# Two-layer graph attention on one core: turning Prob through DRAM for three items in four, later loads early on, and a new order in the last slots

## The chip, the cores and the metric

The kernel runs on one core of a Trainium2 chip. The metric is the device time of one execution in microseconds, the median of several runs. The engines are TensorE (PE, with its weight loads as PEld), VectorE (DVE), ScalarE (ACT), GpSimd (POOL), and SyncE (SP), which here only issues DMAs.

## What is computed

Thirty-two graphs of 256 nodes with 256 features go through two layers of masked attention, each followed by a residual and a layer norm. Everything is float32.

```python
def layer(x, adj, Wq, Wk, Wv, Wo, bo, gamma, beta):
    sc = einsum('bld,bmd->blm', x @ Wq, x @ Wk) / sqrt(256)
    sc = where(adj == 0, -inf, sc)
    w = softmax(sc, axis=-1)
    y = x + einsum('blm,bmd->bld', w, x @ Wv) @ Wo + bo
    return (y - mean(y)) / sqrt(var(y) + 1e-5) * gamma + beta
x = layer(x, adj, *L0); out = layer(x, adj, *L1)
```

## The kernel before

An **item** is one graph in one layer: 64 items, numbered by their place in `item_order`. After the first ten, items with n % 4 of 2 and 3 are of layer 0, and those with n % 4 of 0 and 1 are of layer 1. Each engine has a program of its own, written out as `slot(0)` to `slot(63)`, and semaphores alone tie the programs together. Within an engine the order is as written; nothing reorders it.

In slot k TensorE projects h for a later item (`project_pair`), multiplies x by h and by the combined value weights (`scores_and_values`, 12 matmuls of 512 columns, L599), and ends with the attention average of item k - 2 (`average`, 12 matmuls of 256 columns, L486). The products are made with split operands: every operand exists as a high half, rounded by ScalarE, and a low half, the difference, made by VectorE or GpSimd. So three matmuls stand for one.

The average needs the softmax weights Prob transposed (`pt_hi`, `pt_lo`, one buffer each). There are two ways to get them:

- **By TensorE** (`turn`, L470): four 128x128 transposes into the PSUM bank `ps_pt`. ScalarE copies it to `pt_hi`, VectorE subtracts to get `pt_lo` (L851, one operand in PSUM).
- **By blocks**, for the items in `BY_BLOCKS` (even items from 8 to 56): VectorE turns 32x32 blocks in place into `p_blocks` (L978). SP writes that to DRAM (`p_bounce`, L433) and reads it back in four DMAs with the blocks exchanged into `p_mid`, which is the memory of `w_WvT` and `w_Wo` of layer 1 (L449). ScalarE makes `pt_hi` from it (L729) in slot k + 2, and GpSimd makes `pt_lo` (L1065) from `p_mid` and `pt_hi`, both in SBUF.

The output of layer 0 travels the same way: `x_mid` (on the memory of further weights), `blocks`, `bounce`, `xt_mid`. `mid_read(k)` gives the slot in which SP issues the four reads into `xt_mid`.

SP's program for a slot, in order: the next transposed x for layer 0 (`load_next_xt`), x and adjacency of the graph four further on, the bounce of a finished x_mid, the bounce of Prob, the output, the reads of `xt_mid`, the reads of `p_mid`. Each waits for its semaphore before the next is looked at, so a DMA that waits holds all that follow.

VectorE's slot runs: residual, mean and reciprocal (L916, L926, L896), `pt_lo`, blocks of x_mid, the mask from the adjacency (L999), low half of h, the two masked maxima (L902), centring (L879), `p_blocks`, low half of v. Through item 56 the sums stay in PSUM (`IN_PLACE`); from item 57 on, y and the centring read SBUF.

Item 59 (`EXTRA`) is turned one slot early into the bank `ps_h`, so that slot 60 averages two items.

Below, "slot 32" and so on name a slot of TensorE's program. In the trace of before slot 32 starts at 205.05 us, slot 33 at 210.59, slot 34 at 216.57 and slot 35 at 222.11.

## Time and profile before

| | us |
|---|---|
| median of 3 runs | 404.59 (404.56 to 405.04) |
| the profiled execution's own time | 405.08 |
| its span in the trace | 403.3 |
| TensorE busy | 386.6 (96%) |
| VectorE busy | 342.1 (85%) |
| GpSimd busy | 320.1 (79%) |
| ScalarE busy | 318.4 (79%) |

The span runs from the first instruction to the last; 1.78 us of the execution lie outside it. A busy time counts an instruction from its start to its modelled end, and on TensorE these overlap, so the distance from one start to the next is the price of a matmul, not its own length. A wait that is shorter than the overlap doesn't show as idle time.

### The profile page before, as it was taken

The numbers are of one execution on the slowest core, as the hardware profiler recorded it, in microseconds if no ns is written. First come the engines' busy times: TensorE is split into PE (matmuls) and PEld (weight loads), VectorE is DVE, ScalarE is ACT, GpSimd is POOL, SyncE is SP. The second block draws the span as 40 slices with busy tenths as digits, with TensorE's granted clock in tenths as the row PEclk, the third lists the DMA queues.
The fourth block names the chain that finished last, engine by engine and source line by source line (L and its number), as shares of the span: only waits on it lengthen the run. The fifth ranks groups of instructions, "written<-read, shape, count | busy, mean of one in ns | idle before, by whom it ended". The sixth has DMA issues, their size and how long they took to land. (4 is left out here: it accounts for less than half of the span.)

```text
span 403.3 us, 8346 instructions
## 1 busy us (share of the span) xinstructions
PE 386.6 (96%) x2206; PEld 337.9 (84%) x2206; DVE 342.1 (85%) x1229; ACT 318.4 (79%) x963; POOL 320.1 (79%) x286
## 2 busy tenths in 40 slices
PE   7999999698999999999999999999999999999982
PEld 7999998587888888888888888888888888887971
DVE  1578999498998979999898988989898988979897
ACT  3476887578898887879888887888888787868783
POOL 1556677688899888989989898988989888967852
PEclk9999999999999999999999999999999999999998
DMA  8990445556565646555656655566576343422122
GB/s 258 324 299 9 156 132 159 182 158 218 183 199 171 197 152 204 165 181 191 187 179 208 180 187 143 186 195 197 169 210 183 106 143 108 141 80 80 54 79 79
DMA packets 78975, 66.88 MB, mean 166 GB/s; under 512 B 6864, under 2 KB 71632, under 8 KB 78928
## 3 DMA queue, kind: packets, MB, share of 16 engines
q1 hardware_dynamic: 78928, 66.35, 52.4%
q8 instruction: 18, 0.29, 0.3%
q14 instruction: 29, 0.24, 0.2%
HBM read 42.99 MB, written 23.33 MB: 164 GB/s over the span
## 5 line engine op out<-in xcount | busy, mean ns | idle before, releaser
L791 ACT ACTIVATE prob<-ps_sv,neg_max 128x256 f32<-128x256 f32 x128 | 60.7, 474 | 53.0 <-DVE neg_max L902 53.0
L599 PE MATMUL ps_sv<-hc_hi,xt_lo 128*128 128x512 f32 x252 | 98.8, 392 | 0.0
L599 PE MATMUL ps_sv<-hc_lo,xt_hi 128*128 128x512 f32 x252 | 98.1, 389 | 0.0
L599 PE MATMUL ps_sv<-hc_hi,xt_hi 128*128 128x512 f32 x252 | 98.1, 389 | 0.0
L1103 POOL TENSOR_TENSOR rstd<-var_eps,minus_half 128x2 f32<-128x2 f32 x64 | 45.1, 704 | 32.3 <-DVE var_eps L868 32.0
L902 DVE CUSTOM_DVE_ANT_0 ps_sv<-ps_sv,mask 128x256 f32<-128x256 f32 x128 | 54.4, 426 | 18.2 <-PE ps_sv L599 17.6
L1059 POOL TENSOR_TENSOR xt_lo<-xt_in,xt_hi 128x512 fp32r<-128x512 f32 x31 | 40.4, 1304 | 23.1 <-ACT xt_hi L716 23.1
L754 ACT ACTIVATE normal<-centred,rstd 128x256 f32<-128x256 f32 x124 | 56.4, 510 | 2.0 <-issue 2.0
L599 PEld LDWEIGHTS ps_sv<-hc_hi,xt_lo 128*128 128x128 f32 x252 | 47.4, 188 | 10.0 <-DVE hc_lo L851 0.2
L599 PEld LDWEIGHTS ps_sv<-hc_hi,xt_hi 128*128 128x128 f32 x252 | 47.3, 188 | 10.0
L599 PEld LDWEIGHTS ps_sv<-hc_lo,xt_hi 128*128 128x128 f32 x252 | 47.4, 188 | 9.5
L851 DVE TENSOR_TENSOR v_lo<-ps_sv,v_hi 128x512 fp32r<-128x512 f32 x64 | 43.0, 672 | 13.8 <-ACT v_hi L798 13.8
L851 DVE TENSOR_TENSOR hc_lo<-ps_h,hc_hi 128x512 fp32r<-128x512 f32 x61 | 41.3, 677 | 8.7 <-ACT hc_hi L705 7.5
L798 ACT ACTIVATE v_hi<-ps_sv 128x256 fp32r<-128x256 f32 x128 | 48.5, 379 | 0.0
L1056 POOL TENSOR_TENSOR xt_lo<-xt_mid,xt_hi 128x512 fp32r<-128x512 f32 x32 | 41.4, 1293 | 5.5 <-ACT xt_hi L712 4.3
L541 PE MATMUL ps_h<-xt_hi,a_lo 128*128 128x512 f32 x102 | 42.4, 416 | 0.7 <-POOL xt_lo L1056 0.7
L1086 POOL TENSOR_TENSOR x_out<-normal,beta 128x512 f32<-128x512 f32 x30 | 39.0, 1299 | 4.4 <-ACT normal L754 4.2
L1097 POOL TENSOR_TENSOR x_bias<-x_in,bo 128x512 f32<-128x512 f32 x32 | 41.8, 1307 | 0.1
L486 PE MATMUL ps_o<-v_hi,pt_lo 128*128 128x256 f32 x128 | 36.9, 288 | 4.2 <-POOL pt_lo L1065 4.1
L541 PE MATMUL ps_h<-xt_lo,a_hi 128*128 128x512 f32 x102 | 40.3, 395 | 0.0
L541 PE MATMUL ps_h<-xt_hi,a_hi 128*128 128x512 f32 x102 | 40.0, 392 | 0.0
L705 ACT ACTIVATE hc_hi<-ps_h 128x512 fp32r<-128x512 f32 x61 | 36.5, 598 | 2.2 <-PE ps_h L486 2.0
(165 smaller groups left out, 1126.4 us busy)
## 6 DMA issues: line engine op xcount, KB each, us to landing
xt_in<-in_x_t_dram SPq DMA_DIRECT2D x32, 256.0 KB, 3.1
adj_in<-in_adj_dram SPq DMA_DIRECT2D x32, 256.0 KB, 4.5
x_in<-in_x_dram SPq DMA_DIRECT2D x32, 256.0 KB, 4.3
bounce<-blocks SPq DMA_DIRECT2D x32, 256.0 KB, 3.0
xt_mid<-bounce SPq DMA_DIRECT2D x128, 64.0 KB, 2.1
out_dram<-x_out SPq DMA_DIRECT2D x30, 256.0 KB, 2.5
p_bounce<-p_blocks SPq DMA_DIRECT2D x25, 256.0 KB, 2.1
w_WvT<-p_bounce SPq DMA_DIRECT2D x52, 64.0 KB, 2.0
```

Source lines behind the costliest of these rows:

```text
L541: last = nc.tensor.matmul(h_bank(it.n), a[it.layer][:, f, rows], xt[:, first:first + 2, f, :], start=(i == 0), stop=(i == len(terms) - 1))
L599: last = nc.tensor.matmul(ps_sv[it.n2][:, c, :, :], u[:, f, rows], h_and_c(w, k, f), start=(i == 0), stop=(i == len(terms) - 1))
L754: last = nc.scalar.activation(normal[it.n2][:, c, :], centred[it.n2][:, c, :], ACT.Identity, scale=rstd[it.n2][:, c:c + 1])
L791: last = nc.scalar.activation(prob[it.n2][:, c, :], ps_sv[it.n2][:, c, 0, :], ACT.Exp, scale=-1.0, bias=neg_max[it.n2][:, c:c + 1], accum_ ...
L798: last = nc.scalar.activation(v_hi[it.n3][:, c, :], ps_sv[it.n2][:, c, 1, :], ACT.Copy)
L851: nc.vector.tensor_tensor(dst, src, hi.bitcast(F32), ALU.subtract).then_inc(done, 1)
L902: nc.vector.tensor_tensor_reduce(out=ps_sv[it.n2][:, c, 0, :], in0=ps_sv[it.n2][:, c, 0, :], in1=mask[it.mask][:, c, :], scale=1.0, scalar ...
L1056: nc.gpsimd.tensor_tensor(by_block(xt_lo[it.n8]), of_blocks(xt_mid[it.b2]), by_block(xt_hi[it.n8]).bitcast(F32), ALU.subtract).then_inc(xt ...
L1059: nc.gpsimd.tensor_tensor(xt_lo[it.n8][:], xt_in[it.b4][:], xt_hi[it.n8][:].bitcast(F32), ALU.subtract).then_inc(xt_lo_done, 1)
L1086: nc.gpsimd.tensor_tensor(x_out[it.b2][:], normal[it.n2][:], per_row(beta[1]), ALU.add).then_inc(out_done, 1)
L1097: nc.gpsimd.tensor_tensor(x_bias[it.n4][:], src[:], per_row(bo[it.layer]), ALU.add).then_inc(x_bias_done, 1)
L1103: nc.gpsimd.tensor_tensor(rstd[it.n2][:], var_eps[it.n2][:], minus_half[:], ALU.pow).then_inc(rstd_done, 1)
```

## The change

More items go by blocks: to the even ones come n = 13, 17, ..., 49 (ten items), so that between 12 and 51 only items with n % 4 of 3 are still turned by TensorE. For n = 12, 16, ..., 48 (`LOW_ON_DVE`, ten items) `pt_lo` moves from GpSimd to VectorE, ahead of the mask in the slot. The loads of x and adjacency for graphs 8 to 11 and of transposed x for graphs 10 and 11 move back by two slots, the latter to the end of SP's slot. Each read of `xt_mid` moves one slot later where its due date set it. In slot 60 the transpose of item 59 stands between the two halves of scores and values instead of ahead of them; in slot 62 ScalarE normalises after `hc_hi` and `pt_hi`; in slot 63 the low half of v is made in two halves.

```diff
-    BY_BLOCKS = [k for k in range(8, 58) if k % 2 == 0]
+    BY_BLOCKS = [k for k in range(8, 58) if k % 2 == 0 or (k % 4 == 1 and 12 < k < 50)]
+    LOW_ON_DVE = [k for k in BY_BLOCKS if k % 4 == 0 and 12 <= k < 52]
...
+    def xt_load_slot(b):
+
+        return b + 2 if b in (6, 7) else POS[0, b]
+
+    def x_load_slot(b):
+
+        return POS[0, b] + (4 if b in (4, 5, 6, 7) else 2)
...
-        return [it for it in at(lambda j: max(block_slot(j), POS[1, ORDER[j][1]] - 7), k) if it.layer == 0]
+        return [it for it in at(lambda j: max(block_slot(j), POS[1, ORDER[j][1]] - 6), k) if it.layer == 0]
...
-                if k > 1 and it.layer == 0 and ORDER[k][1] + 4 < B:
-                    load_next_xt(it)
-                if old is not None and old.layer == 0 and ORDER[k - 2][1] + 4 < B:
+                it = item(k)
+                if k > 1 and k not in (8, 9):
+                    for old in freed_by(xt_load_slot, k):
+                        load_next_xt(old)
+                for old in freed_by(x_load_slot, k):
...
+                if k in (8, 9):
+                    for old in freed_by(xt_load_slot, k):
+                        load_next_xt(old)
...
+                    if k == EXTRA + 1 and c == 0:
+                        turn(item(EXTRA))
...
                 for old in normal_early(k):
-                    normalise(old)
+                    if old.n < EXTRA - 1:
+                        normalise(old)
...
+                for old in normal_early(k):
+                    if old.n >= EXTRA - 1:
+                        normalise(old)
...
+            def low_half_of_loaded_pt(it):
+
+                wait_items(dve, pt_hi_done, it)
+                nc.vector.tensor_tensor(by_block(pt_lo), of_blocks_2(p_mid[rank(it) % 2]), by_block(pt_hi).bitcast(F32),
+                                        ALU.subtract).then_inc(p_lo_dve_done, 1)
...
+                    if old.n in LOW_ON_DVE:
+                        low_half_of_loaded_pt(old)
...
+                if k == EXTRA + 1:
+                    low_half_of_pt(item(EXTRA))
...
                 if k == LAST:
+                    low_half_of_v(it, 0)
                     low_half_of_last(0)
+                    low_half_of_v(it, 1)
...
                 for old in turned(k):
-                    if by_blocks(old):
+                    if by_blocks(old) and old.n not in LOW_ON_DVE:
                         low_half_of_pt(old)
```

GpSimd in slots 34 and 35, before. `w_WvT1` in `pt_lo<-w_WvT1` is the loaded, turned Prob; `w_WqT0` and `w_WkT0` are x_mid buffers.

```order
L1059 TENSOR_TENSOR xt_lo<-xt_in2,xt_hi 128x512
L1065 TENSOR_TENSOR pt_lo<-w_WvT1,pt_hi 128x2x2x128
L1081 TENSOR_TENSOR w_WqT0<-normal0,beta0 128x512
L1103 TENSOR_TENSOR rstd1<-var_eps1,minus_half 128x2
L1097 TENSOR_TENSOR x_bias3<-x_in1,bo0 128x512
L1059 TENSOR_TENSOR xt_lo<-xt_in3,xt_hi 128x512
L1081 TENSOR_TENSOR w_WkT0<-normal1,beta0 128x512
```

The same place after:

```order
L1120 TENSOR_TENSOR xt_lo<-xt_in2,xt_hi 128x512
L1142 TENSOR_TENSOR w_WqT0<-normal0,beta0 128x512
L1164 TENSOR_TENSOR rstd1<-var_eps1,minus_half 128x2
L1158 TENSOR_TENSOR x_bias3<-x_in1,bo0 128x512
L1120 TENSOR_TENSOR xt_lo<-xt_in3,xt_hi 128x512
L1126 TENSOR_TENSOR pt_lo<-w_WvT1,pt_hi 128x2x2x128
L1142 TENSOR_TENSOR w_WkT0<-normal1,beta0 128x512
```

GpSimd's `pt_lo` of slot 34 (item 32) is gone, and one for item 33 stands in slot 35, ahead of the x_mid of that slot.

VectorE from the end of slot 33 through slot 34, before. `p_blocks` is Prob turned in blocks.

```order
L879 SCALAR_TENSOR_TENSOR centred0<-ps_o,neg_mean0,gamma0 128x256 x2
L851 TENSOR_TENSOR v_lo0<-ps_sv1,v_hi0 128x512
L916 SCALAR_TENSOR_TENSOR ps_xt,y_sum1<-ps_xt,row_inv1,x_bias3 128x256 x2
L926 TENSOR_SCALAR neg_mean1<-y_sum1 128x1 x2
L896 RECIPROCAL row_inv1<-row_sum1 128x2
L999 TENSOR_SCALAR mask4<-adj_in0 128x512
L851 TENSOR_TENSOR hc_lo<-ps_h,hc_hi 128x512
L902 ISA ps_sv0,neg_max0<-ps_sv0,mask4 128x256
```

The same place after:

```order
L927 SCALAR_TENSOR_TENSOR centred0<-ps_o,neg_mean0,gamma0 128x256 x2
L1039 STREAM_TRANSPOSE p_blocks<-prob1 128x4x4x32
L893 TENSOR_TENSOR v_lo0<-ps_sv1,v_hi0 128x512
L964 SCALAR_TENSOR_TENSOR ps_xt,y_sum1<-ps_xt,row_inv1,x_bias3 128x256 x2
L974 TENSOR_SCALAR neg_mean1<-y_sum1 128x1 x2
L944 RECIPROCAL row_inv1<-row_sum1 128x2
L909 TENSOR_TENSOR pt_lo<-w_Wo1,pt_hi 128x2x2x128
L1060 TENSOR_SCALAR mask4<-adj_in0 128x512
L893 TENSOR_TENSOR hc_lo<-ps_h,hc_hi 128x512
L950 ISA ps_sv0,neg_max0<-ps_sv0,mask4 128x256
```

Two instructions have come in ahead of the masked maxima: the blocks of item 33 and the low half of item 32.

SP from the read of `bounce2` (slot 6) through slot 8, before. `x_in`, `adj_in` and `xt_in` are loads for graphs four further on; `xt_mid` is layer 1's x.

```order
L443 DMA xt_mid0<-bounce2 32x4x128 x4
L365 DMA xt_in3<-in_x_t_dram 128x2x256
L365 DMA x_in1<-in_x_dram 128x2x256
L365 DMA adj_in1<-in_adj_dram 128x2x256
L427 DMA bounce3<-blocks1 128x512
L443 DMA xt_mid1<-bounce3 32x4x128 x4
L365 DMA x_in2<-in_x_dram 128x2x256
L365 DMA adj_in2<-in_adj_dram 128x2x256
L433 DMA p_bounce0<-p_blocks 128x512
L449 DMA w_WvT1<-p_bounce0 32x4x128 x4
```

The same place after:

```order
L472 DMA xt_mid0<-bounce2 32x4x128 x4
L456 DMA bounce3<-blocks1 128x512
L472 DMA xt_mid1<-bounce3 32x4x128 x4
L393 DMA x_in0<-in_x_dram 128x2x256
L393 DMA adj_in0<-in_adj_dram 128x2x256
L462 DMA p_bounce0<-p_blocks 128x512
L478 DMA w_WvT1<-p_bounce0 32x4x128 x4
L393 DMA xt_in2<-in_x_t_dram 128x2x256
L393 DMA x_in1<-in_x_dram 128x2x256
L393 DMA adj_in1<-in_adj_dram 128x2x256
L456 DMA bounce0<-blocks0 128x512
L393 DMA xt_in3<-in_x_t_dram 128x2x256
```

No load stands any more between the read of `bounce2` and that of `bounce3`, and the transposed x for graph 10 (`xt_in2`) now comes behind the reads of the turned Prob of item 8.

## Rows read from the trace of the kernel before

**Rows 1.** The page: TensorE's busy tenths in 40 slices of the span.
```profile
PE   7999999698999999999999999999999999999982
```

**Rows 2.** Timeline, TensorE, slots 32 to 34: start us, length us, line, tiles.
```profile
209.16 0.28 PE L486 MATMUL ps_o<-v_hi,pt_lo 128*128 128x256 f32 x1
...
210.59 0.60 PE L470 MATMUL ps_pt<-ident,prob 128*128 128x128 f32 x4
...
216.57 0.40 PE L541 MATMUL ps_h<-xt_hi,a_lo 128*128 128x512 f32 x1
```

**Rows 3.** Waits, whole span: total, times, longest.
```profile
PEld ps_o L486 <- POOL pt_lo L1065: 7.1, 7, 3.1
```

**Rows 4.** Timeline, weight loads that waited early and late; idle time in brackets.
```profile
73.25 0.19 PEld L541 LDWEIGHTS ps_h<-xt_hi,a_lo 128*128 128x128 f32 x1 [0.95 <-POOL xt_lo L1056]
80.35 0.19 PEld L486 LDWEIGHTS ps_o<-v_hi,pt_lo 128*128 128x128 f32 x1 [3.06 <-POOL pt_lo L1065]
93.14 0.19 PEld L486 LDWEIGHTS ps_o<-v_hi,pt_lo 128*128 128x128 f32 x1 [1.44 <-POOL pt_lo L1065]
336.57 0.19 PEld L486 LDWEIGHTS ps_o<-v_hi,pt_lo 128*128 128x128 f32 x1 [0.72 <-POOL pt_lo L1065]
```

**Rows 5.** Timeline, SP's issues in slots 7 and 8.
```profile
62.70 0.47 SPq L427 DMA_DIRECT2D bounce<-blocks  x1
...
69.96 0.47 SPq L433 DMA_DIRECT2D p_bounce<-p_blocks  x1
73.57 1.75 SPq L449 DMA_DIRECT2D w_WvT<-p_bounce  x4
```

**Rows 6.** Timeline, VectorE, end of slot 33 and slot 34.
```profile
216.73 0.69 DVE L851 TENSOR_TENSOR v_lo<-ps_sv,v_hi 128x512 fp32r<-128x512 f32 x1 [0.18 <-ACT v_hi L798]
217.34 0.48 DVE L916 SCALAR_TENSOR_TENSOR ps_xt<-ps_xt,row_inv,x_bias 128x256 f32<-128x256 f32 x1
...
218.53 0.41 DVE L999 TENSOR_SCALAR mask<-adj_in 128x512 bf16<-128x512 int32 x1
...
219.66 0.42 DVE L902 CUSTOM_DVE_ANT_0 ps_sv<-ps_sv,mask 128x256 f32<-128x256 f32 x1
```

**Rows 7.** Timeline, GpSimd, slots 32 and 34.
```profile
207.51 1.30 POOL L1065 TENSOR_TENSOR pt_lo<-w_Wo,pt_hi 128x512 fp32r<-128x512 f32 x1
...
218.61 1.48 POOL L1065 TENSOR_TENSOR pt_lo<-w_WvT,pt_hi 128x512 fp32r<-128x512 f32 x1
```

**Rows 8.** Timeline, VectorE masks and a centring that GpSimd's work overlaps.
```profile
85.52 0.74 DVE L999 TENSOR_SCALAR mask<-adj_in 128x512 bf16<-128x512 int32 x1
...
380.86 1.52 DVE L879 SCALAR_TENSOR_TENSOR centred<-y,neg_mean,gamma 128x256 f32<-128x256 f32 x1
```

**Rows 9.** Timeline, GpSimd at the same two places.
```profile
84.66 1.32 POOL L1081 TENSOR_TENSOR w_WkT<-normal,beta 128x512 f32<-128x512 f32 x1
...
380.54 1.56 POOL L1097 TENSOR_TENSOR x_bias<-w_WqT,bo 128x512 f32<-128x512 f32 x1
```

**Rows 10.** Timeline, ScalarE, slot 34.
```profile
216.59 0.63 ACT L716 ACTIVATE xt_hi<-xt_in 128x512 fp32r<-128x512 f32 x1
...
217.91 0.62 ACT L729 ACTIVATE pt_hi<-w_WvT 128x512 fp32r<-128x512 f32 x1
...
220.18 0.47 ACT L791 ACTIVATE prob<-ps_sv,neg_max 128x256 f32<-128x256 f32 x1 [0.24 <-DVE neg_max L902]
```

**Rows 11.** Timeline, VectorE, slots 7 and 8: blocks of x_mid 3 and of Prob 8.
```profile
58.86 0.70 DVE L978 STREAM_TRANSPOSE blocks<-w_Wo 128x512 f32<-128x512 f32 x1
...
64.91 0.70 DVE L978 STREAM_TRANSPOSE p_blocks<-prob 128x512 f32<-128x512 f32 x1
65.54 0.65 DVE L851 TENSOR_TENSOR v_lo<-ps_sv,v_hi 128x512 fp32r<-128x512 f32 x1
```

**Rows 12.** The page, DMA issues: KB each, median us from issue to landing.
```profile
xt_in<-in_x_t_dram SPq DMA_DIRECT2D x32, 256.0 KB, 3.1
```

**Rows 13.** Timeline, TensorE's wait in slot 62.
```profile
386.77 0.39 PE L486 MATMUL ps_xt<-v_hi,pt_lo 128*128 128x256 f32 x1 [1.03 <-DVE pt_lo L851]
```

More of the change, by code:

```diff
@@ L136, in block_slot, with freed_by @@
         return beta_slot(j) if prompt(j) or j in QUICK else beta_slot(j) + 1
+    def xt_load_slot(b):
+        return b + 2 if b in (6, 7) else POS[0, b]
+    def x_load_slot(b):
+        return POS[0, b] + (4 if b in (4, 5, 6, 7) else 2)
+    def freed_by(slot_of, k):
+        return [item(POS[0, b]) for b in range(B - 4) if slot_of(b) == k]
     def mid_blocks(k):
@@ L152, in rank, with lows_on_dve, lows_on_pool, wait_p_low @@
         return BY_BLOCKS.index(it.n)
+    def lows_on_dve(n):
+        return sum(j <= n for j in LOW_ON_DVE)
+    def lows_on_pool(n):
+        return sum(j <= n for j in BY_BLOCKS) - lows_on_dve(n)
+    def wait_p_low(eng, dve_done, pool_done, n):
+        if n in LOW_ON_DVE:
+            eng.wait_ge(dve_done, lows_on_dve(n))
+        else:
+            eng.wait_ge(pool_done, lows_on_pool(n))
     def next_x(k):
@@ L281, in gnn_two_layers @@
         p_loaded = [sem(f"p_loaded{i}") for i in range(2)]
-        p_blocks_done, p_lo_done = sem("p_blocks_done"), sem("p_lo_done")
+        p_blocks_done, p_lo_done, p_lo_dve_done = (sem(n) for n in ("p_blocks_done", "p_lo_done", "p_lo_dve_done"))
         warm_set, ident_zero, ident_done, consts_done, gamma_done = (
@@ L649, in slot @@
                 for old in turned(k):
-                    if (k == old.n + 2 or old.n == EXTRA) and not by_blocks(old):
+                    if k == old.n + 2 and not by_blocks(old):
                         turn(old)
@@ L769, in slot @@
                 for old in turned(k):
-                    if (k == old.n + 2 or old.n == EXTRA) and not by_blocks(old):
+                    if k == old.n + 2 and not by_blocks(old):
                         high_half_of_pt(old)
                 for old in normal_early(k):
-                    normalise(old)
+                    if old.n < EXTRA - 1:
+                        normalise(old)
                 for old in turned(k):
@@ L798, in slot @@
                     last = nc.scalar.activation(v_hi[it.n3][:, c, :], ps_sv[it.n2][:, c, 1, :], ACT.Copy)
+                    if k == EXTRA + 1 and c == 0:
+                        high_half_of_pt(item(EXTRA))
+                    if k == LAST and c == 0:
+                        last.then_inc(v_hi_done, 1)
                 last.then_inc(v_hi_done, 1)
@@ L927, in mean_of, with low_half_of_v @@
                                                -1.0 / D, None, ALU.mult)
+            def low_half_of_v(it, c):
+                dve.wait_ge(v_hi_done, ITEMS + c)
+                nc.vector.tensor_tensor(v_lo[it.n3][:, c, :], ps_sv[it.n2][:, c, 1, :],
+                                        v_hi[it.n3][:, c, :].bitcast(F32), ALU.subtract).then_inc(v_lo_done, 1)
             def low_half_of_last(c):
@@ L942, in slot @@
                 for old in turned(k):
-                    if (k == old.n + 2 or old.n == EXTRA) and not by_blocks(old):
+                    if k == old.n + 2 and not by_blocks(old):
                         low_half_of_pt(old)
+                    if old.n in LOW_ON_DVE:
+                        low_half_of_loaded_pt(old)
                 for mid in mid_blocks(k):
@@ L969, in slot @@
                     blocks_of_prob(it)
-                low_half(it, v_hi_done, v_lo[it.n3][:], ps_sv[it.n2][:, :, 1, :], v_hi[it.n3][:], v_lo_done)
+                if k < LAST:
+                    low_half(it, v_hi_done, v_lo[it.n3][:], ps_sv[it.n2][:, :, 1, :], v_hi[it.n3][:], v_lo_done)
                 if k == 3:
```

7 lines of the change are left out of this document (3 added, 4 removed).

## The prediction

> **What bounds the kernel now.** I read the page's slices first: TensorE is busy in nine tenths or more of nearly every slice [rows 1]. So I then read its timeline by the distance between starts. Slot 34 starts 5.98 us after slot 33 [rows 2]. Slot 33's own transposes, at 210.59, belong to it; slot 32 had none and took 5.54 (205.05 to 210.59, the slot times given above). The 0.44 us between them is what turning an item on TensorE costs: four transposes and a slower first matmul after them. Where TensorE does wait, the wait list names GpSimd's `pt_lo`: seven times, 7.1 us [rows 3]. Those are weight loads, which sit idle some 0.17 us anyway: the loads of the 3.06 and 1.44 us waits [rows 4] set TensorE back by 2.98 and 1.27 by the starts around them. Everything else waits for TensorE, by a small margin. In slot 32 `pt_lo` ends at 208.81 [rows 7] and the average begins at 209.16 [rows 2]: 0.35 us of slack, 4.11 us into the slot.
>
> **The transposes taken away.** Ten items (13 to 49) at 0.44: **-4.4 us**. That is all gain if nobody makes TensorE wait instead.
>
> **What comes in for them, followed through one group (slots 33 to 36).** Lengths are the strides between starts, times are within the slot.
> - VectorE gets `p_blocks` in slot 33, 0.63 us as from 64.91 to 65.54 [rows 11]. It stands ahead of the low half of v, which had waited 0.18 [rows 6], and starts some 0.1 before that wait did, so the residual of slot 34 begins at 1.1 instead of 0.77 (217.34) [rows 6].
> - 1.19 us later (217.34 to 218.53) it reaches the new `pt_lo`, at 2.3. The operation reads two SBUF tensors. GpSimd, freed of its own `pt_lo` of 218.61 [rows 7], starts the x_mid of that slot in its place, at 2.0, and needs 1.3. It is there first.
> - What happens to the one who comes second is in the trace. A mask that came at 85.52 during a GpSimd operation ended at 86.26; that one had ended at 85.98. A centring with both tensor operands in SBUF came at 380.86 and ended at 382.38; GpSimd's had ended at 382.10 [rows 8, 9]. Both ended 0.28 us after GpSimd, whenever they had come, the centring after 1.52 us. A `pt_lo` of 512 elements has twice the centring's 256 and should end some 0.5 behind, at 3.8; its next instruction starts at 3.75 instead of 2.9.
> - Then mask 0.37 and low half of h 0.6: the first masked maximum starts at 4.7, where it did at 3.09 (219.66) [rows 6]. ScalarE's Prob follows by 0.52 (220.18) [rows 10], and ScalarE's next slot begins some 1.44 after that, with the second half and both copies of v done: 6.7, or 1.15 into slot 35.
> - In slot 35 ScalarE does `xt_hi` and the normalising (1.32, from 216.59 to 217.91) and `pt_hi` of item 33 (0.62) [rows 10]: 3.1. GpSimd's `pt_lo` takes 0.08 to start and 1.30 [rows 7]: 4.5. The average could start at 4.11. **First stall 0.40, and 0.09 for a slower first matmul: 0.49.**
> - VectorE's lag isn't gone: its mask in slot 35, at 4.0, meets that `pt_lo` (3.2 to 4.5) and by [rows 8, 9] ends at 4.75. With the same chain, item 34's `pt_lo` on GpSimd ends at 4.5 in slot 36. **Second stall 0.52; if the mask slips through, 0.24.** I take 0.38, between the two.
> - In slot 37 VectorE again waits for TensorE's scores, as in slot 33, and the lag is gone. So every group starts afresh.
>
> Ten groups at 0.87: **+8.7 us**. Bounds: nothing (VectorE not held up; then both `pt_lo` just fit), and 1.01 per group, +10.1 (all held up).
>
> ScalarE gains and loses nothing (a copy from SBUF, 0.62, for one from PSUM). The one `p_blocks` buffer is free in time: a bounce lands long before the next item's blocks, a slot later. SP has five more issues a group and enough room: the turned Prob of item 33 lands 0.6 into slot 35 and is wanted at 2.5, item 34's at 1.6 into slot 36 for 2.5.
>
> A rule that speaks against this part: the Trainium skill, SBUF — State Buffer, "Who interferes with whom", says that a VectorE instruction with two SBUF inputs contends with a GpSimd instruction that reads SBUF, and that issue order decides who blocks. It names tensor_tensor, which the rows above don't show. By it the 1.5 us stand and the sum is as above; without it the new `pt_lo` would take as long as a subtraction from PSUM, and the first rival holds.
>
> **The loads early on.** Before, the bounce of x_mid 3 was issued at 62.70, behind three loads and SP's wait for the bounce before it. That of Prob 8, behind its reads and two more loads, went out at 69.96 and was read at 73.57 [rows 5]. TensorE lost 0.91 (xt_lo at 73.25), 2.98 and 1.27 [rows 4]: 5.16. Without the loads, x_mid 3 is read near 62, as its blocks are done by 59.6, and Prob 8 near 68.5, as its blocks are done by 65.6 [rows 11]; I estimate 2.5 to 3 us for a bounce, from the 3.6 of 69.96 to 73.57. In slot 10 the reads of x_mid fill the landing time of the bounce of Prob 10 instead of following it, which ends the 1.27. What is late next: transposed x for graph 10, now issued near 70.3, lands about 73.4 [rows 12], and ScalarE wants it ahead of `pt_hi` in slot 10, which now starts at 73.25 - 0.91 = 72.3. That leaves a stall of about 0.4 in slot 10 and some danger of more. **-4.6 us** (bounds -3.0 and -5.2).
>
> **The reads of x_mid one slot later.** Three late stalls of this kind, the largest 0.72 at 336.57 [rows 4], came when SP stood before a bounce just issued while the reads of Prob queued behind. Less the 0.17 each, the two for which the bounce now has landed are 0.55 and 0.23: **-0.8 us** (bounds 0 and -1.5; the others came from slow landings, which can return). The cover is the landing time of Prob's own bounce.
>
> **The end.** Slot 60's wait for Prob 59 goes, but the low half for it is now last on VectorE, and the second average waits about as long: nothing, or +0.4. In slot 62 the normalising behind `pt_hi` keeps GpSimd's addition out of VectorE's centrings, one of which took 1.52 [rows 8] instead of 0.48: the 1.03 us wait at 386.77 [rows 13] shrinks by about half. Halving the last low half of v saves 0.25. **-0.7 us** (bounds +0.5 and -1.8).
>
> **The sum.** Profiled execution 405.08 - 4.4 + 8.7 - 4.6 - 0.8 - 0.7 = 403.3. The median stands 0.5 below the profiled execution, so **402.8 us**.
>
> **Rivals.**
> 1. VectorE isn't held up: it gets there before GpSimd, or this instruction isn't subject to it. For: the difference of arrival is only 0.3 us. Against: both arrivals hang on the same TensorE event, so it doesn't wander. No stalls but 0.05 a group: 405.08 - 4.4 + 0.5 - 6.1 - 0.5 = 394.6. Chance 0.20.
> 2. Held up, but only one of the two stalls comes, because somewhere in four links of ScalarE and GpSimd there is half a microsecond that I don't see: 0.45 per group, 398.6. Chance 0.13.
> 3. The slower side: the `pt_lo` of item 32, which I have ending at 3.8 for an average at 4.11, comes late itself. That needs 0.3 us more, from a ScalarE that makes `pt_hi` later or a GpSimd operation that is itself stretched. Then slot 34 stalls too, by 0.4 or more, and with the other two at their upper bound a group costs 1.4: 402.8 + 5.3 = 408.1. Against it: `pt_hi` of item 32 is made at 1.34 to 1.96, well ahead. Chance 0.20.
> 4. The early loads give nothing, since the late transposed x takes the place of the late Prob: 402.8 + 3 = 405.8. Chance 0.05.
>
> **How the numbers follow.** My own case, 401.3 to 405.4 with the stalls anywhere from 0.7 to 1.01, has 0.42. What a measurement here can tell from no change is 0.2%, 0.8 us: 403.8 to 405.4. My case gives 0.27 faster, 0.10 same, 0.05 slower; rivals 1 and 2 are faster; 3 is 0.17 slower and 0.03 same; 4 is 0.02 same and 0.03 slower. Together 0.60, 0.15, 0.25. The range must leave out no more than 0.2: it goes from the middle of rival 1, 394.6, to 407.6, within rival 3.
>
> **What would show it.** Right: VectorE's new `pt_lo` means about 1.5 us over ten, each ending about 0.5 after a GpSimd operation; the weight loads of the averages in slots n % 4 = 3 and 0 wait for GpSimd's `pt_lo`, some twenty times and near 9 us plus their 0.17 each; slots n % 4 = 1 and 2 without a wait. Before 95 us only one stall under a microsecond. Wrong: a mean near 0.7 us points to rival 1, a wait for VectorE's `pt_lo` in slot 34 to rival 3, ScalarE waiting for `xt_in` near 72 us to rival 4. The prediction falls if group length (slots 33 to 37, 23.04 before) is under 22.9, where I expect 23.5.

## The result: 1.1% slower, and the profile after

| | before | after |
|---|---|---|
| median of 4 runs each, us | 404.57 (404.51 to 405.04) | 409.16 (408.00 to 410.02) |
| ratio after to before | | 1.0109, 95% interval 1.0082 to 1.0136 |
| profiled execution / its span | 405.08 / 403.3 | 409.36 / 407.6 |
| TensorE, VectorE, ScalarE, GpSimd busy | 386.6, 342.1, 318.4, 320.1 | 388.0, 357.6, 315.5, 321.3 |
| moved by DMA, MB | 66.88 | 72.13 |

I had forecast 402.8 us in a range of 394.6 to 407.6. The time lies above both. In what follows, a run more than 1.5% above the fastest of its kernel counts as slow and stays out of the ratios; medians and ranges are of all runs. The loss sorts itself by the starts of TensorE's slots:

| stretch of TensorE's program | before | after | forecast | measured |
|---|---|---|---|---|
| start to slot 8 (program unchanged) | 58.95 | 60.10 | 0 | +1.15 |
| slots 8 to 12 | 35.73 | 30.74 | -4.6 | -4.99 |
| slots 13 to 52, ten groups | 231.34 | 238.96 | +4.1 (-4.4 + 8.7 - 0.2) | +7.62 |
| slot 53 to the end | 77.28 | 77.80 | -1.25 (-0.7, reads -0.55) | +0.52 |
| span | 403.3 | 407.6 | -1.75 | +4.3 |

The groups first. These are the page's slices of after, to be read beside [rows 1]; TensorE is as full as before, VectorE is at nine tenths from the first group on.

```profile
PE   7999999999999999999999899999999999999992
PEld 6898998888888887878788688888878888787881
DVE  1578999999999999999897999999999999769897
```

The wait list of after, where [rows 3] had seven waits of 7.1 us:

```profile
PEld ps_o L518 <- POOL pt_lo L1126: 8.8, 13, 1.2
PEld ps_xt L518 <- POOL pt_lo L1126: 8.4, 10, 1.4
```

That is 23 waits, one for each average in slots n % 4 = 3 and 0 of the groups and three more. Now one group, slots 42 to 44, that has nothing irregular in it: TensorE (first instruction of slots 42, 43, 44, 45, and the two averages that waited), then VectorE, then GpSimd.

```profile
264.83 0.40 PE L573 MATMUL ps_h<-xt_hi,a_lo 128*128 128x512 f32 x1
270.37 0.40 PE L573 MATMUL ps_h<-xt_hi,a_lo 128*128 128x512 f32 x1
274.87 0.39 PE L518 MATMUL ps_xt<-v_hi,pt_lo 128*128 128x256 f32 x1 [0.23 <-POOL pt_lo L1126]
276.40 0.40 PE L573 MATMUL ps_h<-xt_hi,a_lo 128*128 128x512 f32 x1
280.95 0.39 PE L518 MATMUL ps_o<-v_hi,pt_lo 128*128 128x256 f32 x1 [0.27 <-POOL pt_lo L1126]
282.49 0.60 PE L502 MATMUL ps_pt<-ident,prob 128*128 128x128 f32 x4
```

```profile
265.94 0.48 DVE L964 SCALAR_TENSOR_TENSOR ps_xt<-ps_xt,row_inv,x_bias 128x256 f32<-128x256 f32 x1
...
267.12 1.54 DVE L909 TENSOR_TENSOR pt_lo<-w_Wo,pt_hi 128x512 fp32r<-128x512 f32 x1
268.58 0.41 DVE L1060 TENSOR_SCALAR mask<-adj_in 128x512 bf16<-128x512 int32 x1
...
269.52 0.42 DVE L950 CUSTOM_DVE_ANT_0 ps_sv<-ps_sv,mask 128x256 f32<-128x256 f32 x1
...
274.36 0.73 DVE L1060 TENSOR_SCALAR mask<-adj_in 128x512 bf16<-128x512 int32 x1
```

```profile
266.82 1.29 POOL L1142 TENSOR_TENSOR w_WqT<-normal,beta 128x512 f32<-128x512 f32 x1
...
273.51 1.30 POOL L1126 TENSOR_TENSOR pt_lo<-w_WvT,pt_hi 128x512 fp32r<-128x512 f32 x1
...
279.61 1.29 POOL L1126 TENSOR_TENSOR pt_lo<-w_Wo,pt_hi 128x512 fp32r<-128x512 f32 x1
```

In slot 42, GpSimd's x_mid comes at 1.99 and VectorE's `pt_lo` at 2.29; GpSimd ends at 268.11, `pt_lo` at 268.66, 0.55 later, after 1.54 us. The first masked maximum starts 4.69 into the slot. GpSimd's own `pt_lo` ends 4.44 into slot 43, which takes 6.03 instead of 5.54. There the mask meets that `pt_lo` and needs 0.73, and slot 44 takes 6.09 where 5.54 is a slot without a stall. The two stalls add 0.49 + 0.55 to a group, and the transposes that are gone take 0.44 away: this group takes 23.64 (the quiet ones 23.61 to 23.64), where it took 23.04.

Three groups, slots 25 to 36, took longer than that: 23.96, 24.42 and 25.03. ScalarE waited in them for the reads of Prob. First ScalarE's two longest waits there, then what SyncE had issued before the first.

```profile
194.40 0.63 ACT L763 ACTIVATE pt_hi<-w_WvT 128x512 fp32r<-128x512 f32 x1 [1.21 <-DMA w_WvT<-p_bounce]
219.35 0.63 ACT L763 ACTIVATE pt_hi<-w_Wo 128x512 fp32r<-128x512 f32 x1 [1.73 <-DMA w_Wo<-p_bounce]
```

```profile
183.26 0.43 SPq L393 DMA_DIRECT2D x_in<-in_x_dram  x1
183.74 0.47 SPq L393 DMA_DIRECT2D adj_in<-in_adj_dram  x1
184.31 0.41 SPq L456 DMA_DIRECT2D bounce<-blocks  x1
186.59 0.34 SPq L462 DMA_DIRECT2D p_bounce<-p_blocks  x1
186.99 0.43 SPq L466 DMA_DIRECT2D out_dram<-x_out  x1
191.07 1.27 SPq L478 DMA_DIRECT2D w_WvT<-p_bounce  x3
...
193.90 0.41 SPq L462 DMA_DIRECT2D p_bounce<-p_blocks  x1
```

SyncE waits 4.48 us for this bounce to land (186.59 to 191.07; two groups earlier the same one took 2.1). The bounce at the same place of the next group, issued at 211.00, was read at 215.83, 4.83 us later. The next bounce, whose blocks were ready at 192.36, goes out at 193.90, since SyncE stood in between. The page's row for this DMA in after, with the median from issue to landing (2.1 us before):

```profile
p_bounce<-p_blocks SPq DMA_DIRECT2D x35, 256.0 KB, 2.7
```

Behind slot 53 the gains of slot 62 (6.59 for 7.56, -0.97) and of slot 54 (5.54 for 6.10) came, and were eaten: slot 60 took 8.12 for 7.50, slot 56 took 6.61 for 5.78 behind another late landing (1.15 us), and slot 59 took 6.65 for 6.00 with TensorE's weight load waiting for nothing that the profile shows.

```profile
350.33 0.63 ACT L763 ACTIVATE pt_hi<-w_Wo 128x512 fp32r<-128x512 f32 x1 [1.15 <-DMA w_Wo<-p_bounce]
```

```profile
366.11 0.19 PEld L573 LDWEIGHTS ps_h<-xt_hi,a_lo 128*128 128x128 f32 x1 [0.32 <-issue]
```

### The profile page after: what moved, and what is told of

Read it like the earlier page. It is cut to its first block and busy times, and to the rows that moved or that the text cites. A ratio compares the mean times of both kernels' runs of the same rounds, so it can differ in the third digit from the quotient of the medians.

```text
span 407.6 us, 8347 instructions
## 1 busy us (share of the span) xinstructions
PE 388.0 (95%) x2166; PEld 332.5 (82%) x2166; DVE 357.6 (88%) x1240; ACT 315.5 (77%) x963; POOL 321.3 (79%) x286
## 2 busy tenths in 40 slices
DMA packets 86175, 72.13 MB, mean 177 GB/s; under 512 B 7664, under 2 KB 77552, under 8 KB 86128
## 5 line engine op out<-in xcount | busy, mean ns | idle before, releaser
L1120 POOL TENSOR_TENSOR xt_lo<-xt_in,xt_hi 128x512 fp32r<-128x512 f32 x31 | 40.4, 1306 | 23.2 <-ACT xt_hi L750 22.3
L893 DVE TENSOR_TENSOR v_lo<-ps_sv,v_hi 128x512 fp32r<-128x512 f32 x63 | 42.0, 667 | 9.4 <-ACT v_hi L836 9.4
L573 PE MATMUL ps_h<-xt_hi,a_lo 128*128 128x512 f32 x102 | 41.5, 407 | 0.1
```

The source lines that it names most:

```text
L573: last = nc.tensor.matmul(h_bank(it.n), a[it.layer][:, f, rows], xt[:, first:first + 2, f, :], start=(i == 0), stop=(i == len(terms) - 1))
L893: nc.vector.tensor_tensor(dst, src, hi.bitcast(F32), ALU.subtract).then_inc(done, 1)
L1120: nc.gpsimd.tensor_tensor(xt_lo[it.n8][:], xt_in[it.b4][:], xt_hi[it.n8][:].bitcast(F32), ALU.subtract).then_inc(xt_lo_done, 1)
```

## The experiments

Theory: (a) VectorE's `pt_lo` is held by GpSimd's x_mid, since both read SBUF, and the lag passes through ScalarE to GpSimd's `pt_lo` and so to two averages; (b) the late landings are bounces that queue behind loads. Rivals: VectorE's program, or GpSimd's, is too long for the slot whatever is shared; the landings are late by themselves. The experiments ran on three chips, each time beside the kernel before, which took 405.1 to 405.8 us by round (single runs 403.1 to 407.8). The changed kernel itself was not among them; it is compared by the runs and the trace above. Diffs are against the changed kernel unless said otherwise.

### The parts apart

```diff
-    BY_BLOCKS = [k for k in range(8, 58) if k % 2 == 0 or (k % 4 == 1 and 12 < k < 50)]
-    LOW_ON_DVE = [k for k in BY_BLOCKS if k % 4 == 0 and 12 <= k < 52]
+    BY_BLOCKS = [k for k in range(8, 58) if k % 2 == 0]
+    LOW_ON_DVE = []
```

> The changed kernel with the set of items that go by blocks as before (even items 8 to 56) and every loaded pt_lo on GpSimd again: what is left of the change is the early loads, the later reads of x_mid and the end slots. Theory: the groups of four slots are back at 23.0 us, slots 9 to 13 keep their gain of 5.0 us (the trace of the changed kernel against before) and the rest some 0.5 to 1: 398.5 to 399.5 us, 5 to 6 below the kernel before. Rival: the first eight slots of the changed kernel, 1.15 us longer though their program did not change, are longer for a reason in the change, and what the loads give early is lost again later: 401 or more.

Measured: 400.32 us (399.68 to 400.53), ratio 0.9857 (0.9841 to 0.9873). Slots 8 to 12 take 31.20, seven of the ten groups 23.04. The part without the 35 items is a gain of 5.4 us. Slot 8 starts at 59.34; in the profiled executions below it starts anywhere from 58.87 to 59.74, and at 60.73 in one (of 411.66 us), though nothing ahead of it differs, so I take the later start in after for scatter too.

The opposite, the 35 items alone on the kernel before (`BY_BLOCKS` and `LOW_ON_DVE` as changed; loads, reads and end undone):

> The kernel before with only the part that lets 35 items go by blocks, ten of their low halves on VectorE; loads, reads of x_mid and the end are as before. Theory (the parts add up: loads, reads and end -5.4 us by the kernel with these alone, the changed kernel +4.6 in all): 405.4 + 10 = 415, between 412 and 417. Rival (much of the loss comes from the parts together, as reads of x_mid a slot later standing before those of Prob): 406 to 410.

Measured: 412.52 us (411.67 to 413.83), ratio 1.0175 (1.0132 to 1.0217), below my 415: on its own the part costs 7.2. Nine of its ten groups take 23.61 to 23.64 as in after; the tenth, 25.21, has a late landing. Together with -5.4 that makes +1.8, and the changed kernel had +4.6 on its own chip. The 2.8 us between them are as much as late landings cost in after (below), but the two sums are from different chips, and that the landings are the difference is not shown: the groups of this run have late landings of their own.

Item 59 turned ahead of scores and values again, from the kernel with loads and end alone; TensorE's part is shown, ScalarE's and VectorE's change likewise:

```diff
-                    if k == EXTRA + 1 and c == 0:
-                        turn(item(EXTRA))
...
-                    if k == old.n + 2 and not by_blocks(old):
+                    if (k == old.n + 2 or old.n == EXTRA) and not by_blocks(old):
                         turn(old)
```

> The kernel with the loads and the end alone (25 items by blocks), with the turn of item 59 in slot 60 back where it was before: ahead of scores and values on TensorE, and ScalarE's and VectorE's halves of it at the head of the slot. Theory: slot 60 takes 7.5 us again instead of 8.1, and the kernel 399.7 instead of 400.3. Rival (the end slots cannot be taken apart, the wait moves to slot 61 or 62): 400.3 or slower.

Measured: 399.17 us (398.69 to 400.96), ratio 0.9869 (0.9829 to 0.9910), the fastest kernel with right results. Slot 60 is back at 7.51, slot 62 keeps its 6.60. The move of item 59 was a loss of 0.6 in the profile; the rest of the new end is a gain of 1.0.

Then, from that kernel, the reads of x_mid where they were:

```diff
-        return [it for it in at(lambda j: max(block_slot(j), POS[1, ORDER[j][1]] - 6), k) if it.layer == 0]
+        return [it for it in at(lambda j: max(block_slot(j), POS[1, ORDER[j][1]] - 7), k) if it.layer == 0]
```

> The kernel with 25 items by blocks and item 59 turned as before (399.17 us), with the reads of x_mid back in the slots where they were. Theory: the three late stalls of the kernel before return in part, 0.3 to 0.9 us in slots 24, 52 and 54: 399.5 to 400.1. Rival (the stalls came from landings that vary from run to run): 399.2 and no stall there.

Measured: 404.72 us (403.93 to 407.66). That is 5.5 us slower (on another chip; against the kernel before on each chip it is 5.7), ten times what I had expected, and not where I had expected it: slots 11 and 12 take 7.31 and 8.95 instead of 5.98 and 5.82, and the late slots hardly change. SyncE, first with the reads as before, then with the reads one slot later:

```profile
76.63 1.98 SPq L472 DMA_DIRECT2D xt_mid<-bounce  x4
78.66 0.97 SPq L393 DMA_DIRECT2D xt_in<-in_x_t_dram  x2
79.67 0.47 SPq L393 DMA_DIRECT2D x_in<-in_x_dram  x1
...
81.21 0.43 SPq L462 DMA_DIRECT2D p_bounce<-p_blocks  x1
86.04 1.74 SPq L472 DMA_DIRECT2D xt_mid<-bounce  x4
87.83 0.67 SPq L478 DMA_DIRECT2D w_Wo<-p_bounce  x1
```

```profile
79.03 0.34 SPq L462 DMA_DIRECT2D p_bounce<-p_blocks  x1
79.46 0.88 SPq L472 DMA_DIRECT2D xt_mid<-bounce  x2
...
81.33 1.86 SPq L478 DMA_DIRECT2D w_Wo<-p_bounce  x4
```

With the reads a slot earlier, SyncE stands from 72.39, where it has just written an x_mid to DRAM, to 76.63, where it can read it. The transposed x for graph 11 goes out only at 78.66 (72.46 with the later reads), and ScalarE waits 2.87 us for it in slot 11; the Prob of item 10 is read at 87.83 instead of 81.33. Slots 8 to 12 take 35.48, nearly what they took before the change (35.73), and 31.10 with the later reads. With the old reads slots 9 and 10 do gain 3.7 us (13.17 for 16.88), but slots 11 and 12 give 3.5 of it back (16.26 for 12.80). The gain that I had put down to the early loads needs both edits; the loads alone give 0.25. The later reads alone were not timed.

### The port

All loaded low halves on GpSimd (`LOW_ON_DVE = []`, 35 items by blocks):

> The changed kernel with all 35 loaded pt_lo on GpSimd, none on VectorE. Theory (VectorE's pt_lo is held for 0.85 us by GpSimd's x_mid, and that lag makes both stalls of a group): without it a group of four slots falls from 23.63 to between 22.7 and 23.2 us; not all the way, since the blocks of item 33 still push VectorE's mask of slot 34 back by 0.1 to 0.3 us, behind the start of GpSimd's pt_lo, which then holds the mask. Kernel 400 to 405 us. Rival (GpSimd cannot carry a fourth operation of 1.3 us a group and becomes the bound): as slow as the changed kernel or slower, 409 and up, with the averages waiting for GpSimd's pt_lo in the slots of items n % 4 = 0 too.

Measured: 405.38 us (403.29 to 408.36), groups 23.07 to 23.89. In slot 42 VectorE's mask comes at 2.29 behind GpSimd's `pt_lo` of 2.05 and takes 1.34. Moving the operation back changes which VectorE instruction is held, and shortens the lag, as VectorE has one operation less: the first masked maximum starts at 4.15 instead of 4.69, the first stall is gone and 0.47 is left of the second. That is the 23.07 of the quietest groups, within the 22.7 to 23.2 of the theory; the reads of Prob, for which ScalarE waited 10.5 us in 16 places, cover it.

VectorE's `pt_lo` with one operand in PSUM:

```diff
-                nc.vector.tensor_tensor(by_block(pt_lo), of_blocks_2(p_mid[rank(it) % 2]), by_block(pt_hi).bitcast(F32),
+                nc.vector.tensor_tensor(by_block(pt_lo), by_block(ps_pt), by_block(pt_hi).bitcast(F32),
```

> The changed kernel, but VectorE's loaded pt_lo subtracts from the PSUM bank ps_pt instead of from the loaded Prob in SBUF: the same instruction in the same place with one operand moved, its values are not Prob's low half. Theory (two operands in SBUF are what makes VectorE wait for GpSimd): its mean falls from 1.53 to about 0.7 us, the mask behind it may be held by 0.2, the two stalls of a group (0.49 and 0.53) shrink to 0.2 together at most, a group takes 22.6 to 22.9 us and the kernel 399 to 402. Rival (VectorE's program is simply too long for the slot, whatever port it reads from): the mean stays at 1.5 or the stalls stay with a short pt_lo, 407 or more.

Measured: 407.24 us (404.55 to 409.46). The instruction took 0.67 to 0.69 in all ten places, but the kernel was no faster beyond its scatter: ScalarE waited 10.6 us for reads of Prob, 17 times.

GpSimd's x_mid behind VectorE's `pt_lo` and mask:

```diff
                     if not prompt(old.n) and old.n not in QUICK:
+                        if k - 2 in LOW_ON_DVE:
+                            pool.wait_ge(mask_done, it.b + 1)
                         add_beta(old)
```

> The changed kernel, but in the slots where VectorE makes the loaded pt_lo, GpSimd waits for VectorE's mask before it starts its x_mid. The work is the same, only who comes first differs. Theory: pt_lo takes 0.7 us, the mask 0.4, GpSimd's x_mid runs 1.3 us later into time that it has, a group takes 22.6 to 22.9 us and the kernel 399 to 402, less if the Prob of item 33 lands in time. Rival (GpSimd has no such time: its reciprocal root, x_bias and the next xt_lo come late in turn): 405 or more, with TensorE waiting for GpSimd's xt_lo or pt_lo in the next slot.

Measured: 405.88 us (402.66 to 409.54), ratio 0.9974 (0.9941 to 1.0006), 0.67 to 0.69 again, groups from 22.77 to 24.57. Both runs support (a), and both miss the 399 to 402 us. What covers the gain is the landings, with a scatter of 5 to 7 us from run to run, so these had to be taken out.

### The landings

The changed kernel with loads of 8 partitions for graphs 12 to 31, nothing else changed:

```diff
+            def small(rows, it):
+                return rows[:8] if it.b >= 8 else rows
...
-                load(xt_in[it.b4], xt_rows[it.b + 4], xt_loaded[it.b4])
+                load(small(xt_in[it.b4], it), small(xt_rows[it.b + 4], it), xt_loaded[it.b4])
```

> The changed kernel, but every load of x, adjacency and transposed x for graphs 12 to 31 moves 8 of its 128 partitions (16 KB instead of 256 KB); instructions, waits and queue order are the same, the values of these graphs are wrong. Theory (in the changed kernel one part of the loss is traffic, the bounce of Prob landing late behind loads, and the other is the port, which traffic does not touch): p_bounce lands in about 2.1 us as in the kernel before, ScalarE never waits for p_bounce after item 12, every group takes 23.6 us with both stalls, the kernel takes 405 to 407 us and the runs lie within 1 us. Rival (late landings are not from the loads): the waits for p_bounce and the spread of several us stay. Other rival (the two stalls are themselves of traffic): groups of 22.6, 397.

Measured: 407.04 us (405.47 to 408.20). All ten groups take 23.60 to 23.63, 236.17 in sum against 238.96 in after, and the bounce lands in the 2.1 us of the kernel before:

```profile
p_bounce<-p_blocks SPq DMA_DIRECT2D x35, 256.0 KB, 2.1
```

The two stalls stay to 0.01 us, and with small loads no landing costs a group of this run anything. But ScalarE still waited for two, by 1.02 and 0.85 us, before it caught up, and they are the bounces of the same two slots, 29 and 33, as the two longest waits of after. They took 4.37 and 4.11 us here, 4.48 and 4.83 in after, so loads are not what makes these two late, and the rival (late by themselves) holds for them. What their windows have and others lack is in the trace's list of DMA queues, here from 184 to 192 us:

```profile
q8 instruction: 1, 0.02, 0.7%
q14 instruction: 1, 0.01, 0.4%
p_bounce<-p_blocks SPq DMA_DIRECT2D x1, 256.0 KB, 4.4
```

Beside the program's own DMAs run transfers of the kind `instruction`, of 16 KB (q8) and of 8 KB (q14). SyncE stood waiting for 24 of the 35 bounces, so that their landing can be read. The 15 with no such transfer between issue and landing took 2.08 to 2.18 us, the seven with one or two of 8 KB 2.31 to 2.76, and the two with both kinds 4.37 and 4.11. In the kernel before, the two of 4.41 and 4.10 (slots 21 and 51) each had one of 16 KB. That these transfers are the cause is argued from where they fall; no run moved them on purpose. It fits that in the two kernels below with small loads and early masks, where the 16 KB one began only 2.06 us after the bounce of slot 33, that bounce took 2.6 us. With the real loads most other bounces of the groups are slower too (2.5 to 3.4 us as a rule, the slowest 4.12), and the lateness costs the groups 2.8 us.

The scatter didn't fall to 1 us. Slot 56, where no load is left in any kernel, took 8.73 us with ScalarE waiting 2.2 us for Prob: its reads landed 3.4 us after the last was issued, 1.6 in the kernel with loads and end alone, and a transfer of 16 KB of that kind fell on them too.

The two small-load kernels that take the conflict of VectorE's `pt_lo` with GpSimd's x_mid away, one by the order of GpSimd, one by the operand:

> The changed kernel with GpSimd's x_mid behind VectorE's pt_lo and mask, masks where they were, and small loads (8 of 128 partitions for graphs 12 to 31, values wrong). To be read beside the same small loads with the order of the changed kernel (407.04 us, pt_lo 1.54, groups 23.62). Theory (port): pt_lo 0.67 in all ten, first masked maximum 3.8 us into the slot instead of 4.69, first stall gone, of the second 0.1 to 0.3 left, groups of 22.6 to 22.9 us, kernel 398 to 400. Rival (GpSimd 1.4 us later makes its own pt_lo late): groups over 23.2, kernel over 403.

> The changed kernel with VectorE's loaded pt_lo reading the PSUM bank ps_pt in place of the loaded Prob, and small loads (both give wrong values). GpSimd's order is that of the changed kernel and its x_mid still starts 0.3 us ahead of pt_lo. Theory (port, two SBUF operands): pt_lo 0.67, the mask behind it starts at 2.9 and is held to about 3.6 by the end of GpSimd's x_mid at 3.3, first stall gone, of the second 0.2 to 0.5 left, groups of 22.8 to 23.1 us, kernel 399.5 to 402. Rival (length of VectorE's program): groups of 23.6, 407.

Measured: 399.36 us (398.72 to 401.89) and 401.10 us (400.59 to 403.62). The first, TensorE's starts of slots 42 to 45, then VectorE and GpSimd in slot 42:

```profile
256.56 0.40 PE L577 MATMUL ps_h<-xt_hi,a_lo 128*128 128x512 f32 x1
262.10 0.40 PE L577 MATMUL ps_h<-xt_hi,a_lo 128*128 128x512 f32 x1
267.64 0.40 PE L577 MATMUL ps_h<-xt_hi,a_lo 128*128 128x512 f32 x1
273.35 0.60 PE L506 MATMUL ps_pt<-ident,prob 128*128 128x128 f32 x4
```

```profile
258.85 0.67 DVE L913 TENSOR_TENSOR pt_lo<-w_Wo,pt_hi 128x512 fp32r<-128x512 f32 x1
```

```profile
259.94 1.29 POOL L1146 TENSOR_TENSOR w_WqT<-normal,beta 128x512 f32<-128x512 f32 x1 [1.35 <-DVE mask L1064]
```

Slot 43 takes 5.54, slot 44 takes 5.71: first stall gone, 0.17 left of the second, groups of 22.75 to 22.77 in eight of ten. VectorE arrives at the same 2.29 and does the same work. In the other kernel GpSimd keeps its place ahead, `pt_lo` takes 0.67 and the mask behind it is the one held:

```profile
260.91 0.67 DVE L913 TENSOR_TENSOR pt_lo<-ps_pt,pt_hi 128x512 fp32r<-128x512 f32 x1
261.50 0.71 DVE L1064 TENSOR_SCALAR mask<-adj_in 128x512 bf16<-128x512 int32 x1
```

Its groups take 23.03 to 23.05 in eight of ten, the first stall gone, 0.43 of the second left. Against 23.62 the conflict costs 0.86 us a group, and its removal by order gave 7.7 us on the kernel (8.2 against the kernel before, as the two ran on different chips). In both kernels the two groups that took longer, by 0.3 to 0.7 us, are those of slots 29 to 36, with the same two bounces at 3.75 to 4.08 us.

### Mends that failed

The loads all at the end of SyncE's slots n % 4 = 3, or at their head. The slots change as shown; for the end, the calls also move behind the reads in the slot:

```diff
-        return b + 2 if b in (6, 7) else POS[0, b]
+        return b + 2 if b in (6, 7) else POS[0, b] | (b > 7)
...
-        return POS[0, b] + (4 if b in (4, 5, 6, 7) else 2)
+        return POS[0, b] + (4 if b in (4, 5, 6, 7) else 2 if b < 8 else 5 - b % 2)
```

> The changed kernel, only the loads of x, adjacency and transposed x from item 11 on are issued at the end of SyncE's slots n % 4 = 3. Theory: the late landings (2.6 us in the profiled execution of the changed kernel) go and the two stalls of 0.49 and 0.53 us a group stay: 23.6 us in every group, 405 to 406.5 us with a spread of about 1 us. Rival (late landings are a consequence of VectorE's lag, not of the loads): the spread and the waits for p_bounce stay.

> The changed kernel, the loads from item 11 on issued at the head of SyncE's slots n % 4 = 3, right behind the reads of the Prob of n % 4 = 2, some 8.7 us ahead of the next bounce of Prob (at the slot's end, where they stood in the runs of the round before, it was 4.5 us, and that bounce took 5.4 us instead of 2.2). Theory: 1.5 MB need about 5 us at the 316 GB/s seen there, so the bounce finds the engines free, landings are in time, the two stalls stay: 405 to 407 us, spread about 1 us. Rival: the jam moves to the bounce of x_mid or to the reads of item n % 4 = 2 and comes back from there: 408 or more.

Measured: 419.54 us (418.55 to 420.40) and 432.42 us (430.65 to 434.48). The first, SyncE around the bounce of item 48:

```profile
310.81 0.94 SPq L393 DMA_DIRECT2D xt_in<-in_x_t_dram  x2
...
313.34 0.47 SPq L393 DMA_DIRECT2D adj_in<-in_adj_dram  x1
314.20 0.34 SPq L461 DMA_DIRECT2D bounce<-blocks  x1
315.37 0.34 SPq L467 DMA_DIRECT2D p_bounce<-p_blocks  x1
315.77 0.61 SPq L471 DMA_DIRECT2D out_dram<-x_out  x1
320.81 1.74 SPq L483 DMA_DIRECT2D w_Wo<-p_bounce  x4
```

The bounce behind six loads and an x_mid lands after 5.44 us. The nine bounces at this place took 4.36 to 6.70, the two with no transfer of kind `instruction` on them 4.36 and 4.84, where those of the other slots took mostly 2.1 to 2.3: loads ahead make a bounce late by themselves. VectorE's `pt_lo` becomes the late one (12.0 us of waits on TensorE's weight loads). At the slot's head the loads stand before x_mid's bounce and its reads instead: ScalarE waited 33.6 us for `xt_mid`. I had looked at one of the two kinds of traffic that loads can delay. Small portions between the bounces, as the kernel before has them, are better.

GpSimd second and each mask one slot earlier, in four kernels (real loads; with the loads at the slot's end; at its head with item 59 undone; small loads):

```diff
-                if it.layer == 0 and k > 0:
-                    make_mask(it)
+                for new in at(mask_slot, k):
+                    make_mask(new)
```

> The changed kernel with GpSimd's x_mid behind VectorE's pt_lo and mask, as in the run before, and with each mask of items 14 to 51 made one slot earlier, so that no mask is left in the slot in which GpSimd makes the pt_lo of items n % 4 = 1. Theory (the second stall is left over from that mask, which GpSimd held for 0.2 to 0.6 us): the averages of items n % 4 = 2 no longer wait, a group without a late landing takes 22.6 us, and the kernel is 2 to 3 us faster than with GpSimd second alone (405.9): 403 to 404; the spread of its runs, which comes from landings, stays at several us. Rival (the second stall comes from the landing of Prob or from ScalarE's own length): no gain against 405.9.

> The kernel of the run before with the loads of x, adjacency and transposed x, from item 11 on, all issued at the end of SyncE's slots n % 4 = 3, where no Prob travels. Theory (the landings of Prob that come late, and the spread of several us between runs, are loads that stand in the 16 DMA engines ahead of the bounce): ScalarE waits for p_bounce less than 1 us in all, groups take 22.6 us, the runs lie within 1 us of each other as in the kernel with 25 items by blocks, and the time is 400.3 - 4.4 + 0.6 = 396.5, up to 398. Rival (the bounce is slow by itself, or 1.3 MB in one slot only move the jam): 400 or more and the spread stays.

> The changed kernel with all mends together: GpSimd's x_mid behind VectorE's pt_lo and mask, masks one slot earlier, loads at the head of slots n % 4 = 3, item 59 turned as before. Theory: groups of 22.6 to 22.8 us, 396 to 398 us, below the 399.2 of the best kernel with 25 items by blocks. Rival (35 round trips through DRAM are too many for the DMA engines beside the loads): 400 or more and a spread of several us.

> The kernel with GpSimd second and the masks one slot early, with the small loads of the first run of this round (values wrong in the same way). It shows what the order on VectorE and GpSimd is worth without traffic. Theory: both stalls are gone or under 0.15 us, a group takes 22.6 to 22.8 us, the kernel 396.5 to 398.5 us, some 9 us below the same loads with the order of the changed kernel. Rival (GpSimd second costs as much elsewhere): 401 or more.

Measured: 406.95 (404.42 to 411.66), 423.08, 423.18 and 400.85 us (399.96 to 402.46). No gain over leaving the masks: groups of the last one take 23.2, against 22.76 with the masks in place. The mask that left slots n % 4 = 2 meets GpSimd's x_out (185.43, 1.29 us) in the slot before. It is held there until 0.28 us behind x_out's end, though by the trace it starts 0.04 us ahead of it:

```profile
185.39 1.61 DVE L1068 TENSOR_SCALAR mask<-adj_in 128x512 bf16<-128x512 int32 x1
```

VectorE's residual in the next slot then starts at 1.96 instead of 1.11. I took the stall that was left for GpSimd's chain instead, and let GpSimd wait for `pt_lo` alone, with small and with real loads:

> The kernel with masks early and small loads (values wrong as there), but GpSimd waits only for VectorE's pt_lo before its x_mid, no longer for the mask behind it: its chain of x_mid, rstd, x_bias, xt_lo and pt_lo starts 0.4 us earlier. Theory (the 0.46 us left in slots n % 4 = 3 is GpSimd's own chain, which was pushed back by 1.3 us): the stall there falls to about 0.1, a group from 23.2 to 22.8 us, the kernel from 400.9 to 397 to 398 us. Rival (it is ScalarE's lag behind Prob): group and time stay within 0.5 us of 400.9.

> The same order with the real loads, and item 59 turned as in the kernel before; a correct kernel with 35 items by blocks. Theory (traffic delays the bounce of Prob, and with 35 bounces there is no slack for it): p_bounce lands in 3 us instead of 2.1, ScalarE waits for it some 10 times, and the time is 400 to 404 us with a spread of 2 us or more, so no better than 25 items by blocks (399.2). Rival (with the stalls gone the landings have slack again): 396.5 to 398.5.

Measured: 402.45 us (401.58 to 403.92), groups still 23.2: that theory fell. With real loads 404.87 us (402.90 to 407.79), ratio 0.9992 (0.9959 to 1.0024), bounces landing in 3.2 us by the median: no better than before, and well behind 25 items by blocks.

## Why the prediction was wrong

- **The transposes taken away, -4.4.** Right: a slot without them takes 5.54, one with them 5.98, after as before.
- **The port and the order of arrival.** Right, and close. I had `pt_lo` at 2.3 and its end some 0.5 behind GpSimd's: it came at 2.29 in the quiet groups and took 1.53 to 1.54 in eight of ten, ending 0.55 after GpSimd. In two, Prob was late, GpSimd had finished, and it took 0.69. The rule of the Trainium skill that I had weighed (SBUF — State Buffer, "Who interferes with whom"), that two SBUF inputs make a VectorE instruction contend with GpSimd's reads and that issue order decides, agrees with the three arrangements of this instruction: held as second, 0.67 as first, 0.67 with one operand in PSUM. The mask behind it, with a single input in SBUF, was held as well, so two inputs are not the only case here. Rival 1 is out.
- **The second stall, taken at 0.38.** The step "I take 0.38, between the two" was mis-sized. My own chain gave 0.52; the mask at 3.99 into slot 43 was held to 4.72 (I had 4.0 and 4.75), as in all the quiet groups, and the stall was 0.55. Nothing in the working gave a reason for the half. That is 1.5 us over the ten groups.
- **"SP has five more issues a group and enough room."** The step that failed outright. I took a landing's usual time for its time. The bounce shares the DMA engines with 1.5 MB of loads a group and with transfers of kind `instruction`: its median was 2.7 us and single ones took over 4, and then SyncE stands and the next bounce goes out late too. That is 2.8 us in after, by the same kernel with small loads (one trace of each). Neither my bounds nor a rival had it. The share of the loads and that of the instruction transfers are not told apart: the two latest bounces are as late with small loads, but cost a group nothing there.
- **Early loads, -4.6, and later reads, -0.8.** The size of the first came out (-4.99), but by luck: by the run with the old reads the loads alone bring 0.25. They end the stalls of slots 9 and 10 as I had said, and the new stalls of slots 11 and 12 take the gain back unless the reads come later, which lets SyncE reach the next loads in time. What rival 4 feared, a late transposed x in the place of the late Prob, is what happens without the later reads, with graph 11 and 2.87 us.
- **The end, -0.7.** Slot 62's "about half" came as -0.97, and the 0.25 for the halved low half of v as 0.05 (slot 63 to the end, 14.80 to 14.75). Slot 60's "nothing, or +0.4" was +0.6, and undoing item 59 gave it back. Slot 59's 0.65 I had not foreseen. There it shows in no kernel with 25 items and in all with 35 but the four in which TensorE had stood 2 to 3 us in slot 56; the kernel with 25 items and the old reads has a wait of that kind at the end of slot 11 (0.89 us). TensorE's weight load is shown as waiting for "issue"; why stays open.
- **Start to slot 8, +1.15.** By all other profiles scatter: the one of before was among the earliest, that of after the latest but one. It is part of the gap between the two profiles and not shown to be part of the change.

The errors against the sum: 1.5 for the second stall, 2.8 for landings, 1.8 for the end, 1.15 for the head, less 0.4 for slots 8 to 12 and 0.7 for a late landing of before (slots 21 to 24) that wasn't there after: 6.15, where the profiled execution missed its forecast by 6.1.

Rival 3 gave nearly the time (408.1), but not the mechanism: the average of slot 34 waited for its `pt_lo` only where Prob landed late.

## What to carry to other kernels

An instruction that is moved between VectorE and GpSimd has to be placed against every instruction of the other that it can meet, and the price is not its own length but the lag it hands down the chain; where both sides hang on the same event, the less urgent one can be made to wait for the other (a gain of 0.86 us a group here, with small loads). A round trip through DRAM that is in time by its median is not in time where other transfers share the engines and one queue issues it all: give it the slack of its slow case, and look for that case among the single landings, the instruction transfers included. When two edits of a queue's order are made together, time one without the other before the gain is put down to either.
